# Identity products on TensorE during three waits of an attention and feed-forward kernel

### What does this kernel compute?

```
x = x + layernorm(attention(layernorm(x)))         # mask: offsets 0, 1, 2, 4, ..., 256
xr = mu_r * x' + (1 - mu_r) * previous(x')          # x' = layernorm(x)
xk = mu_k * x' + (1 - mu_k) * previous(x')
ffn = sigmoid(xr @ W_r.T) * (relu(xk @ W_k.T) ** 2 @ W_v.T)
x = x + layernorm(ffn)
```

### Which lines change?

It adds a helper that multiplies the identity with the doubled identity (256 columns, f32) into a PSUM area, and calls it at four places: six times before the weights are waited for; eleven times before the probabilities' transposes of the first pair; six times before the first feed-forward transposes of the last pair, and three times behind them. What it writes is read by nobody.

```diff
             ident = ident2[:, 0:P]
+            def keep_clock(free, n):
+
+                for _ in range(n):
+                    nc.tensor.matmul(free, ident, ident2[:, :], start=True, stop=True)
+
             pe.wait_ge(pool_const, 8)
+            keep_clock(at_ps[1][:, 0:2, :], 6)
             pe.wait_ge(w_loaded, 80)
...
                     scores(b, 1, 2)
+                if c and not b:
+                    keep_clock(sc_ps[:, 0:2, :], 6)
                 if c:
                     transpose_x1(c, 0)
+                if c and not b:
+                    keep_clock(sc_ps[:, 0:2, :], 3)
                 if b:
                     values(b, 1)
...
                 if b:
+                    if not c:
+                        keep_clock(at_ps[1][:, 0:2, :], 11)
                     transpose_probabilities(b)
```

### Where does the old version spend its time?

How to read it: one execution, slowest core, us unless ns; L and a number is a source line. 1 busy time by engine, 2 the same in 40 slices (tenths; PEclk the granted TensorE clock), 3 DMA queues, 4 the chain that set the end, 5 groups by cost and what they waited for, 6 DMA issues and landing times.

```text
span 344.1 us, 6243 instructions
## 1 busy us (share of the span) xinstructions
PE 273.1 (79%) x1988; PEld 204.8 (60%) x2003; DVE 266.7 (78%) x685; ACT 245.5 (71%) x693; POOL 246.1 (72%) x343
## 2 busy tenths in 40 slices
PE   0667179979997899789987999699978997893760
PEld 0332178559864787378746885488557864792550
DVE  4488857888988988898889898989888978890141
ACT  0540236797699778977898699958997699659761
POOL 4100486649995999689976998699959995797314
PEclk9989659989999999999999999999999999999596
DMA  6012001100031003100310021101010011000101
GB/s 171 12 62 61 0 2 61 65 0 3 8 116 62 2 0 122 61 0 0 122 60 0 0 84 38 61 0 61 0 61 0 15 49 61 2 1 1 63 0 61
DMA packets 7216, 13.31 MB, mean 39 GB/s; under 512 B 1312, under 2 KB 2080, under 8 KB 7200
## 3 DMA queue, kind: packets, MB, share of 16 engines
q1 hardware_dynamic: 5216, 8.85, 7.4%
q10 hardware_dynamic: 1984, 4.26, 3.4%
HBM read 4.72 MB, written 4.19 MB: 26 GB/s over the span
## 4 chain that ended last, share of the span: by engine, by line
POOL 35%; PE 27%; ACT 19%; DVE 10%; issue 6%; DMA 2%; SPq 1%; POOLq 1%; DVEq 0%
POOL pv L240 17%; PE at_ps L842 8%; POOL ln_rstd L329 6%; ACT xn L624 5%; ACT xn L713 5%; POOL prob L368 4%; PE xk_ps L799 3%; PE q_ps L805 2%; DVE total L524 2%; PE sc_ps L818 2%; POOL ln_rstd L346 2%; ACT yn L627 2%; PE sc_ps L827 2%; PE xk_ps L864 2%; DVE qk L506 2%
## 5 line engine op out<-in xcount | busy, mean ns | idle before, releaser
L506 DVE SCALAR_TENSOR_TENSOR qk<-q_ps,b_col,k_sb 128x512 f32<-128x512 f32 (+2 forms) x192 | 102.2, 610 | 18.2 <-PE q_ps L805 18.2
L240 POOL TENSOR_TENSOR pv<-probT,v_sb 128x512 f32<-128x512 f32 (+2 forms) x118 | 98.5, 868 | 3.2 <-ACT probT L664 3.2
L842 PEld LDWEIGHTS at_ps<-ident,pv 128*128 128x128 f32 x640 | 73.9, 143 | 18.4 <-issue 9.5
L842 PE MATMUL at_ps<-ident,pv 128*128 128x128 f32 x640 | 82.1, 276 | 1.8 <-POOL pv L240 1.8
L368 POOL TENSOR_TENSOR prob<-prob,inv 128x640 f32<-128x640 f32 x16 | 24.7, 1543 | 36.3 <-DVE inv L527 35.6
L231 DVE TENSOR_TENSOR pv<-sc_ps,v_sb 128x512 f32<-128x512 f32 x64 | 40.0, 677 | 5.5 <-PE sc_ps L827 5.1
L818 PE MATMUL sc_ps<-qk,head_sum 128*32 128x512 f32 (+1 forms) x384 | 38.0, 526 | 2.2 <-DVE qk L506 2.2
L624 ACT ACTIVATE un<-u,ln_shift,ln_rstd 128x128 f32<-128x128 f32 x64 | 26.4, 484 | 8.8 <-POOL ln_shift L362 8.8
L346 POOL TENSOR_TENSOR ln_rstd<-ln_var,minus_half 128x4 f32<-128x4 f32 x16 | 16.3, 1017 | 22.6 <-ACT xn L713 22.6
L329 POOL TENSOR_TENSOR ln_rstd<-ln_veps,minus_half 128x4 f32<-128x4 f32 (+1 forms) x24 | 29.9, 1248 | 1.9
L864 PE MATMUL xk_ps<-wr_cur,xe 128*128 128x128 f32 x128 | 27.5, 299 | 4.7 <-ACT v_sb L654 4.0
(11 more groups left out here) (92 smaller groups left out, 558.4 us busy)
## 6 DMA issues: line engine op xcount, KB each, us to landing
x_sb<-in_L_attn_x SPq DMA_DIRECT2D x16, 256.0 KB, 2.8
x_res<-x_sb ACTq DMA_DIRECT2D x8, 512.0 KB, 2.9
out<-o_sb SPq DMA_DIRECT2D x7, 512.0 KB, 2.8
out<-o_sb SPq DMA_DIRECT2D x2, 256.0 KB, 2.0
w_qkv<-in_L_attn_W_qkv SPq DMA_DIRECT2D x1, 192.0 KB, 3.9
w_ffn<-in_L_ffn_W_r SPq DMA_DIRECT2D x1, 64.0 KB, 4.2
bp_all<-in_L_attn_b_proj ACTq DMA_DIRECT2D x1, 64.0 KB, 6.2
w_ffn<-in_L_ffn_W_k SPq DMA_DIRECT2D x1, 64.0 KB, 4.3
```

The costliest lines, as they stand in the source:

```text
L240: last = eng.tensor_tensor(pv[s][:, n, js:js + blocks, :].rearrange("p j (h d) -> p (j h) d", d=DH), probT[s][:, w, jt * H:(jt + blocks) * ...
L506: last = nc.vector.scalar_tensor_tensor(qk[s][:, n, jt, pt], q_ps[:, jt, pt], b_col[:, 0:1], k_sb[s][:, js, ps], ALU.add, ALU.mult)
L842: last = nc.tensor.matmul(at_ps[s][:, jt, :], pv[s][:, m, js, :], ident2[:, P - a:2 * P - a], start=start and m == groups[n][0] and jt == ...
```

### How long did it take before?

| quantity | value |
|---|---|
| median of three runs | 344.95 us (343.7 to 345.12) |
| profiled execution | 345.84 us, span 344.1 us |
| TensorE matmul busy | 273.1 us (79%) |
| VectorE busy | 266.7 us (78%) |
| GpSimd busy | 246.1 us (72%) |
| ScalarE busy | 245.5 us (71%) |
| mean granted TensorE clock | 0.945 of full speed |

### What was expected?

The prediction took TensorE's half-clock work behind three waits, partly on the chain that sets the end, as the bound. It summed 344.95 - 0 - 1.2 - 2.8 = 340.95 and said 341.2 us, range 339.3 to 343.4.

### Faster or slower?

Faster: a run takes 1.1% less time than it did.

| | before | with the change |
|---|---|---|
| median of five runs | 343.76 us (343.4 to 345.12) | 340.34 us (338.76 to 342.36) |
| ratio, 95% interval | 1 | 0.9886 (0.9859 to 0.9913) |
| profiled execution | 345.84 us, span 344.1 us | 342.36 us, span 340.6 us |
| TensorE matmul busy | 273.1 us | 283.9 us |
| mean granted clock | 0.945 | 0.953 |

The kernel before was timed twice more, which moved its median from 344.95 to 343.76 us; the ratio rests on all five. It is not the quotient of the two medians, which is 0.990 and lies inside its interval. The profiled execution of the change is the slowest of its five: the others had spans of 338.6 (three times) and 337.0 us at clocks of 0.959 and 0.971.

A forecast was written before the change was run, and what follows sets the result against it.

The forecast's parts named there:

- drain: Third wait, 314.0 to 318.2 us: shorter transposes, keys product and gate pieces, less about 0.5 for ScalarE, give 2.8 us.
- second wait: TensorE's 7.30 us idle before the transposes at 42.12: eleven products keep the clock up, worth 1.2 us.
- first wait: Before 9.16 us, ahead of the weights: clock sinks or has not risen before the large products, worth 0 us.
- A fall in the pause: The 1.84 us before 46.78: a falling clock gives back half of 1.4 us; if held, another 1.5 come.
- keys product: In the last pair's feed-forward: 2.08 us against 0.88 at full clock, so 1.1 us saved.
- the gate: In the last pair's feed-forward: eight pieces of 0.43 us on the chain, which halve, so 1.7 us saved.
- The steady slots: Between fill and end: no term of their own; the sum subtracts the fill's 1.2 us in full.
- The way to slower: Fillers at half clock end 2.4 us late from 34.8 and 1.1 late from 314.0, giving 348.4 us; slower 0.03.

### Why was the prediction right, and where its terms were off?

The change makes TensorE multiply the identity in three waits: for the weights at the start, for the first probabilities at 34 to 42 us, and for the normalized attention output of the last pair at about 313 us. The prediction was 341.2 us, 3.75 below 344.95; measured were 340.34 us, a ratio of 0.9886 (0.9859 to 0.9913), that is 3.9 us of 344.95, and 3.4 below the 343.76 us that the kernel before showed over five runs. The total came out close; of its three terms the drain's is well supported, the second wait's is a mean over executions that differ, and the first wait's is not settled.

**Main cause.** The drain gives the most: with its nine products alone the kernel is at 0.9933 (0.9905 to 0.9961), 2.3 us by the ratio and 1.9 between the medians; the second wait's eleven alone give 0.9968 (0.9941 to 0.9996), 1.1 and 0.9 us; the first wait's six alone 1.0014 (0.9985 to 1.0043). What they give is TensorE's clock. In the drain two runs show it: with the nine products the granted clock stays at full speed (2.4 GHz) where it was half (1.2 GHz), and the product of the feed-forward keys takes 1.14 us for 2.08. One product in place of the nine let the clock sink, and the time was that of before (1.0013, 0.9996 to 1.0031). That TensorE has just run something is not enough. The three waits timed alone add up to 2.9 us by their ratios, where the whole change shows 3.9 (3.0 to 4.9) and the change without the first wait's products 2.8 (1.8 to 3.8). The intervals allow the 1.1 us between them; no run shows where it comes from.

**First wait: predicted 0 us, because the clock would not have risen or would sink before the large products; the six products were to end before the weights arrive.** The clock did what was forecast. With the change it rose (three transposes took 0.55 us for 0.88), TensorE did 1.55 us of work between 8 and 12 us, and from 12 to 16 us the clock was at half; the four transposes at 12 us took 1.11 us as before. In two executions of other kernels with these six products (alone, and with everything and four more products) it held through the four transposes (0.66 and 0.65 us), and the large products behind ran at half clock all the same (2.06 and 2.08 us for 2.07). The Trainium skill, "TensorE: Matmul & The Clock Gate", section "What's actually happening", has the gate at half rate by default and after idling, and at full rate after sustained activity; the trace agrees, with 0.86 us for each of the first six products, 0.55 for the transposes behind them, and a granted clock of 0.50 from 12 to 16 us. The end of the six products was forecast too early: they began at 3.84 us, not at about 3, and were over 0.24 us before the weights' transposes with the change, but in the two other kernels the transposes had to follow them, once about 0.6 us after the weights were there. Whether the value is 0 is open. Alone they gave no gain (the interval allows 0.5 us). The first probabilities came 0.43 us sooner in the profile of the change, although its weights came 0.17 later; counted from the weights' arrival, this point comes after 30.65 to 30.82 us in three traces with these products and after 30.83 to 31.42 in five without, 0.5 us between the means.

**Second wait: predicted 1.2 us, transposes of 1.4 us for 2.82, and half of the win given back because the clock falls in the pause behind.** The size agrees with the mean: 1.1 us by the ratio with the eleven products alone (0.1 to 2.0), and 1.1 between the means of three traces with them and four without. There is luck in it. A fall in the pause would by the prediction's own terms have given 0.7 us and a clock that holds up to 2.9, and 1.2 was a value between the two; single executions showed 0.74 us (the change) and 1.93 (the clock held all along) against the one trace of before, and a kernel without the eleven was once 0.99 us shorter there by itself. The picture of one fall in the pause did not hold. The clock changes at another place in each execution: in the change in the midst of the transposes (1.94 us), with the second wait alone not at all (1.53), without the first wait ahead of them (2.82 for the transposes, and 1.54 for the sums behind). The same section of the Trainium skill says that the window over which activity is watched is free-running and does not reset when a kernel starts, so that the point of change varies between runs. That the point varies the traces show, with transposes of 1.53, 1.94 and 2.82 us behind the same eleven products; that this is the reason no run here tests. That GpSimd stops part of it was right: with the clock full throughout, transposes and sums were 2.6 us shorter together and the stretch 1.93, as GpSimd came from the next pair's layer norm 0.44 us after the probabilities were ready and then fed the sums one by one.

**Drain: predicted 2.8 us, made up of 0.5 for the transposes, 1.1 for the keys product, 1.7 for the gate, less 0.5 for ScalarE.** Mechanism right, size too large: 2.40 us between the profiles (28.14 against 25.74 us from the last pair's first residual sum on), 2.3 by the ratio with these products alone (1.3 to 3.3). Two terms were mis-sized. TensorE's savings were 3.05 us where 3.3 was forecast: transposes 1.13 to 0.66, keys 2.08 to 1.14, gate 3.42 to 1.78. And ScalarE takes back 0.65 (3.05 - 2.40) where 0.5 was forecast. The transposes' win reached ScalarE only in part, since it was in the layer norm of the other batch until 318.0 us: measured from the same residual sum, its copy of the transposed values began 0.29 us sooner (7.20 to 6.91, with the start at 318.00 us in ScalarE's timeline). And the gate dropped out of the chain: it ended near 323.2 us, while ScalarE had the squared relu until 322.73 and the other batch's normalizing until 324.28 us, and the second batch's transposes waited for that.

**The steady slots: the sum carried the fill's gain through them unchanged.** That held: 257.55 to 257.89 us in eight traces.

**The way to slower, products that run late at half clock.** It did not come in the second and third waits: the clock was still full when they began, eleven products took 4.91 us and ended 2.6 us before their successors, six took 2.75 and ended 1.63 us before. It did touch the first wait, where the products ran at half clock and in one execution held the weights' transposes back by about 0.6 us.

### What carries over to other kernels?

Idle time of TensorE that ends in work on the critical chain can be filled with products into a free bank when the clock is full at its beginning; count their length at both clocks, and the pauses behind them too, because the clock may sink in any of those (the nine products of the drain held it, one did not, and the six at the start bought nothing that the timing shows). The win is bounded by the engine next in line: 3.05 us of faster TensorE work gave 2.4 here, and in the fill GpSimd capped 2.6 at 1.9. Where the work ahead starts with a transfer, its arrival moves by itself (8.41 to 9.29 us here), so count a stretch behind it from the arrival. A single profile says little about a term near 1 us that hangs on when the clock changes: read several traces, and time each place alone.

### What did the runs show that was not expected?

- The row of the granted clock reads full from the start of the span up to its first change, but the products there are not at full speed: from 4 to 9 us the six products of 256 columns took 0.86 us each under a granted clock of 1.00, the same products at 34 us 0.45 each. Up to the first change, the duration of a product tells the clock, not the row. The kernel before has the same: from 12 to 16 us its row reads 1.00, while four transposes took 1.12 us, where 0.60 to 0.66 is their length at the full clock. This stretch of the change shows it, with TensorE fully busy:

```profile
4.00:8.00 4.00, 4.00 (x10) 3.19 (x11) 2.66 (x17) 0.00 (x0) 0.86 (x4) 1.00 0.92 240
```

- The same eleven products of the second wait left the transposes behind them at 1.53, 1.94 or 2.82 us in four executions, and with none of them the sums behind were once fast by themselves (1.53 us at 45.97 us with the first wait's products alone, 2.82 in the other kernels without the eleven). These swings, up to 1.3 us each, are larger than the second wait's mean gain of 1.1.
